# The third and second from last adjacency transfers, each as one of 120 and one of 8 partitions

## The edit

Transfers 125 and 126 (of 0 to 127) are each issued as two: partitions 0 to 119, and partitions 120 to 127 with a semaphore of their own. ScalarE waits for both ahead of the signs of these two. The bytes are the same; transfer 127 and all others stay whole.

```diff
+    KE = 120
+    SIDES = 2
+    split = {NT * DC - 1 - SIDES + k: k for k in range(SIDES)}
...
+        s_side = [sem(f"s_side{k}") for k in range(SIDES)]
...
-                sp.dma_start(adj_ring[:, slot].rearrange("p q i -> p (q i)"), adj_t[m]).then_inc(s_adj[slot], 16)
+                if m in split:
+                    sp.dma_start(adj_ring[0:KE, slot].rearrange("p q i -> p (q i)"), adj_t[m][0:KE]
+                                 ).then_inc(s_adj[slot], 16)
+                    sp.dma_start(adj_ring[KE:P, slot].rearrange("p q i -> p (q i)"), adj_t[m][KE:P]
+                                 ).then_inc(s_side[split[m]], 16)
+                else:
+                    sp.dma_start(adj_ring[:, slot].rearrange("p q i -> p (q i)"), adj_t[m]).then_inc(s_adj[slot], 16)
...
                 act.wait_ge(s_adj[m % RA], m // RA * 16 + 16)
+                if m in split:
+                    act.wait_ge(s_side[split[m]], 16)
```

## The computation

```python
Wh = h @ W
e = leaky_relu(Wh @ a[:128] + (Wh @ a[128:]).T, 0.2)
attention = softmax(where(adj > 0, e, -9e15), axis=1)
x = layernorm(x + elu(attention @ Wh))
```

## The kernel as it stood

| | before |
|---|---|
| profiled execution | 803.41 us |
| its span | 801.7 us |
| VectorE busy | 499.8 us (62%) |
| ScalarE busy | 566.8 us (71%) |
| GpSimd busy | 390.5 us (49%) |
| TensorE matmul busy | 273.9 us (34%) |
| HBM traffic over the span | 383 GB/s |
| chain of waits: adjacency transfers | 70% of the span |
| chain of waits: ScalarE | 10% |
| chain of waits: VectorE | 7% |

### One profiled run, no edit

How to read it: one execution, slowest core, us unless ns; L and a number is a source line. 1 busy time by engine, 2 the same in 40 slices (tenths; PEclk the granted TensorE clock), 3 DMA queues, 4 the chain that set the end, 5 groups by cost and what they waited for, 6 DMA issues and landing times.

```text
span 801.7 us, 15370 instructions
## 1 busy us (share of the span) xinstructions
PE 273.9 (34%) x5722; PEld 220.0 (27%) x5722; DVE 499.8 (62%) x2060; ACT 566.8 (71%) x373; POOL 390.5 (49%) x403
## 2 busy tenths in 40 slices
PE   5932324242332424242332424242332424242210
PEld 5821213131221313131221313131222313131200
DVE  5584245566747476566757476565757476478886
ACT  2895767777878677776868687777868687777222
POOL 1010767265472727365472727365472727366640
PEclk9955555555555555555555555555555555555555
DMA  8999999999999999999999999999999999995110
GB/s 345 427 426 428 414 406 404 415 411 407 417 407 420 406 418 407 408 412 407 414 408 414 407 403 405 411 400 406 401 409 394 409 408 394 402 394 189 30 34 27
DMA packets 35580, 299.50 MB, mean 374 GB/s; under 512 B 9386, under 2 KB 10938, under 8 KB 18608
## 3 DMA queue, kind: packets, MB, share of 16 engines
q1 hardware_dynamic: 20016, 272.77, 83.0%
q0 software_dynamic: 12896, 21.54, 7.8%
q10 hardware_dynamic: 2592, 4.20, 1.4%
HBM read 298.32 MB, written 8.45 MB: 383 GB/s over the span
## 4 chain that ended last, share of the span: by engine, by line
DMA 70%; ACT 10%; issue 9%; DVE 7%; PE 3%; ACTq 0%; DVEq 0%
DMA adj_ring<-adj_t 70%; ACT mask_ring L405 9%; DVE acc L729 2%; PE psum L997 1%; ACT x_turn L428 1%; PE psum L1038 1%; PE psum L984 0%; DVE pack_tmp L496 0%; DVE stats L762 0%; DVE pack_sum L499 0%; PE psum L1012 0%; DVE agg L743 0%; DVE agg L747 0%; DVE res L758 0%; DVE y_out L789 0%
## 5 line engine op out<-in xcount | busy, mean ns | idle before, releaser
L405 ACT ACTIVATE mask_ring<-adj_ring,half 128x2048 bf16<-128x2048 int32 x256 | 498.1, 1993 | 174.5 <-DMA adj_ring<-adj_t 172.7
L380 POOL DMA_INDIRECT vals<-table,nbr_i x320 | 320.6, 1002 | 312.5 <-DVE nbr_i L611 188.8
L1012 PE MATMUL psum<-pack,mask_ring 128*128 128x8 bf16 x4096 | 149.5, 169 | 427.6 <-ACT mask_ring L405 427.6
L1012 PEld LDWEIGHTS psum<-pack,mask_ring 128*128 128x128 bf16 x4096 | 128.9, 105 | 475.6 <-ACT mask_ring L405 475.3
L557 DVE MAX8 word<-psum 128x8 f32<-128x512 f32 x64 | 44.8, 699 | 250.4 <-PE psum L1012 250.4
L729 DVE SCALAR_TENSOR_TENSOR acc<-vals,wgt,acc 128x129 f32<-128x129 f32 x256 | 79.5, 351 | 4.7
L386 POOL DMA_INDIRECT vals<-table,over_i x64 | 64.2, 1002 | 23.3 <-issue 19.2
L562 DVE MAX8 word<-left 128x8 f32<-128x512 f32 x64 | 44.5, 695 | 2.2
L559 DVE MATCH_REPLACE8 left<-word,psum 128x512 f32<-128x512 f32 x64 | 43.6, 681 | 0.0
L1038 PE MATMUL psum<-vals,spread 128*128 128x129 f32 x128 | 33.9, 442 | 16.5 <-DVE spread L716 16.5
L1007 PE MATMUL psum<-bias_rhs,one_row 1*128 1x512 bf16 x64 | 38.1, 595 | 0.0
(11 more groups left out here) (135 smaller groups left out, 429.7 us busy)
## 6 DMA issues: line engine op xcount, KB each, us to landing
adj_ring<-adj_t SPq DMA_DIRECT2D x128, 2048.0 KB
vals<-table,nbr_i POOLq DMA_INDIRECT x320
table<-vals POOLq DMA_DIRECT2D x4, 1040.0 KB, 20.3
x_all<-x SPq DMA_DIRECT2D x8, 512.0 KB, 6.8
out<-y_out ACTq DMA_DIRECT2D x15, 256.0 KB
vals<-table,over_i POOLq DMA_INDIRECT x64, 6.9
out<-y_out ACTq DMA_DIRECT2D x1, 128.0 KB
out<-y_out ACTq DMA_DIRECT2D x2, 64.0 KB
```

Source lines behind the costliest of these rows:

```text
L380: nc.gpsimd.indirect_dma_start(out=found[:, k, t, s, :], out_offset=None, in_=table, in_offset=bass.IndirectOffsetOnAxis(ap=nbr_i[:, k, t, ...
L405: nc.scalar.activation(mask_ring[:, n % RM].rearrange("p q i -> p (q i)"), adj_ring[:, m % RA, n % DS * CJ:(n % DS + 1) * CJ].rearrange("p ...
L1012: op = nc.tensor.matmul(psum[:, it % 4, at:at + WJ], mask_ring[:, n % RM, q, :], pack[:, :], start=False, stop=True, skip_group_check=True)
```

## Forecast, written ahead of the run

Adjacency transfers were taken to bound the kernel until VectorE's chain takes over at the end. Starting `words` 1.3 us earlier gave 803.27 - 1.3 = 801.9 us, with 801.1 to 802.9 in 8 of 10 cases.

## Timing with the edit

New time over old: 1.0175, so slower.

The kernel with the change takes 816.82 us (median of 4 runs, 816.17 to 817.72), the kernel before 802.88 us in the same session: 13.94 us more, a ratio of 1.0175 (95% interval 1.0157 to 1.0193). It is slower.

What follows compares the result with a forecast made beforehand.

Steps and rivals of the forecast that it cites:

- 5.4 us for eight: In the extra-row case: time for eight rows on one DMA engine, behind the 0.7 us for one row more.
- its strongest way to slower: Late engine gets an extra row: transfer 125 lands about 0.7 us later, kernel takes 804.0 us; chance of slower 0.03.
- the late engine: From 728 us one DMA engine, assumed the sixteenth with partitions 120 to 127, carries the rest alone, some two transfers behind.
- Transfer 125 is what counts: In the tail: with its data early, signs run on from 725.98 and `words` starts about 1.3 us earlier, at most 1.84.
- VectorE's chain: After the last two tiles' `words` begin: VectorE runs nearly without a gap, so the whole tail shifts by the same 1.3 us.
- transfers 126 and 127 count for nothing more: Last tile: they land five and more us earlier without further gain, as `offsets` waits 6.29 us for VectorE until 744.55.
- the second transfer and wait by themselves cost nothing: Issue of transfers 125 and 126: the added issues and waits stand off the path that sets the time.
- The reading of the tail before the change: From 728 us DMA engines mostly idle, share 0.45 then 0.15 at 37 GB/s; one late engine carries the rest alone.
- 803.27 - 1.3: Whole kernel: 1.3 us earlier `words` taken off 803.27 gives 801.9 us, a gain of 0.17%.

## Looking back

### Why the prediction was wrong

**Slower by 14 us, not faster by 1.3.** The main cause of the measured outcome is the writing into SBUF by transfers of fewer than 128 partitions: a 16 KB packet (one row) takes 1255 ns in the median where it took 632, and the traffic from 712 to 722 us falls from 409 to 192 GB/s. With the 120-partition pieces alone, the other 8 partitions left out, the kernel took 816.84 us, cut at partition 64 instead 817.21 us; cut along the row, so that each piece has all 128 partitions, 803.79 us; with the 120 rows written to HBM instead of SBUF 803.73 us. The kernel before took 803.4 us beside these runs. The step that failed is an unspoken one: the prediction gave every row of the new transfers the price of a row of a whole one (5.4 us for eight), and its strongest way to slower went no further than 0.7 us, for one row more on the late engine. That the shape of a transfer could change the price of every packet in flight was not among its cases.

The Trainium skill (SBUF — State Buffer, "Can I just issue two DMAs to hit both halves?") says that the pattern of ports follows a single transfer's span of partitions, and "The only way to hit all 16 ports is one transfer spanning all 128 partitions." By that, a cut by partitions would lose what a cut along the row keeps. The runs agree in the direction: from 712 to 722 us the traffic was 185 to 226 GB/s with pieces of fewer than 128 partitions, 402 with the cut along the row. Which ports the engines met at, no trace here shows.

**The late engine.** The prediction saw one late DMA engine and took it to be the sixteenth, the one of partitions 120 to 127; it said that no row named it. This assumption also failed. With 120 rows of transfers 125 and 126 written to HBM, by 15 engines and at full packet speed, transfers 126 and 127 still came 5.42 us apart, exactly as before, and the kernel took 803.73 us, against 803.78 us with all 128 rows written there. So even with nothing lost on the writes, leaving out this engine would not have brought the gain. Which partitions an engine holds was not seen in any trace.

The number of engines was as the change has it. The Trainium skill (DMA: Bandwidth & Descriptors, "Why a DMA increments its semaphore by 16 and not by 1") says that a transfer from this queue uses the largest number of engines up to 16 that divides the slowest dimension of its source and of its destination. The hardware queue's packets agree: 20,030 after against 20,016 before, 14 more, which is 2 x (15 + 8 - 16) packets if each engine adds one of its own to each piece.

**What held.** Transfer 125 is what counts, and VectorE's chain carries its delay to the end: ScalarE's signs of it came 14.29 us later, VectorE's `words` (the first step on the tile that needs them) 14.30 us later, the span's end 14.3 us later. That transfers 126 and 127 count for nothing more also held: they came 16.8 us later, 2.5 us more than transfer 125, and the end did not follow. That the second transfer and wait by themselves cost nothing held: with the cut along the row, which has both, the kernel took 803.79 us (ratio 1.0003). The reading of the tail before the change, one engine alone with the last rows, held as well: from 732 us on the last nine rows start one behind the other, and the last eight do so with 120 rows written to HBM. The sum of the prediction, 803.27 - 1.3, is 801.97 us as written; 801.9 comes with the unrounded 1.34.

**How far the loss reaches.** The pieces slowed more than themselves. Transfer 124 was whole and was issued ahead of them, and its signs still came 8.0 us later; so 8.0 of the 14.3 us were lost before transfer 125 was the one waited for.

**What stays open.** Why the traffic falls to about a half for all sizes tried. I expected pieces of 112 partitions, seven rows for each of 16 engines, to run near full speed while 104 and 120, eight rows each, did not; with 112 partitions moved and the rest left out the kernel took 815.09 us, with 104 it took 815.41 us. So an account by which pairs of engines hold each other up only with eight rows each does not hold, and the order in which the engines write was not seen.

### What to carry to other kernels

If a transfer into SBUF has to be cut, try first to cut it along the row, with all 128 partitions in each piece; here that cost nothing. Pieces of 64, 104, 112 and 120 partitions about halved the DMA traffic, and also delayed the whole transfer still under way. Before taking load off one DMA engine, find out which one is late, and read a busy share of the DMA engines with the GB/s beside it.

### What the runs showed of the hardware

Two things I had not expected. How much the packets slow hardly depends on the number of engines or of rows: 120 rows on 15 engines, 112 on 16, 104 on 13 and two times 64 on 16 (by the packet counts) all have medians of 1.17 to 1.27 us, against 0.61 to 0.63 without a loss. And the same 120 rows written to HBM run at 611 ns, with SBUF writes of other transfers still under way beside them, so the reads of such a piece cost nothing more.
